# Loading the query weight second, moving two small steps to VectorE, and new instruction orders in a two-layer transformer kernel

### What does this kernel compute?

```python
x = x + xattn(layernorm(x), ctx, ctx, mask, w_q, w_k, w_v, w_o, b_o)   # 32 heads of 8, 8 groups, causal
x = x + ffn_ternary(layernorm(x), w_gate, w_up, w_down, ln_weight)
x = x + wkv(w, u, layernorm(x), ctx)                                   # a scan along the sequence
x = x + ffn_fp8(layernorm(x), w_gating, w_linear)                      # gelu gate, values cast to fp8

def ffn_ternary(x, w_gate, w_up, w_down, ln_weight):
    # bit_linear: activations rounded to 8 bits by row maximum, weights to -1, 0, 1 by mean magnitude
    h = silu(bit_linear(x, w_gate)) * bit_linear(x, w_up)
    h = ln_weight * (h * rsqrt(mean(h * h) + 1e-6))
    return bit_linear(h, w_down)
```

### Which lines change?

Five things change. The first loads are issued in another order: the first tile of x, the query weight, the second tile of x, the context, and then the key and value weight. On ScalarE the activations that only serve to have a table loaded (`load_table`) are reduced from three to one, an Exp ahead of everything else; those behind the first copy, in the fourth stage and at the end of the list are gone. The two small steps of the mean square of stage b (`b_mean_square`) move from GpSimd to VectorE. The scale of the hidden values is computed from the maximum multiplied by the projection's scale (a new step, `b_largest_scaled`) and the root's result, in place of the maximum and the product of the two; `b_scales` becomes two instructions. All lists of calls are put in a new order; the core of them is shown, and the rest of the lists is reordered in the same manner.

```diff
@@ -244,10 +244,10 @@
         def _(sp):
 
             sp.dma_start(x_all[:, 0, :], x_in[:, 0, :]).then_inc(E["ld_x0"], 16)
+            sp.dma_start(wqT[:].rearrange("p i m -> p (i m)"), w_q).then_inc(E["ld_q"], 16)
+            sp.dma_start(x_all[:, 1, :], x_in[:, 1, :]).then_inc(E["ld_x1"], 16)
+            sp.dma_start(ctxT[:].rearrange("p i t n -> p (i t n)"), ctxT_in).then_inc(E["ld_ctx"], 16)
             sp.dma_start(wkv[:].rearrange("p i m -> p (i m)"), w_kv).then_inc(E["ld_kv"], 16)
-            sp.dma_start(ctxT[:].rearrange("p i t n -> p (i t n)"), ctxT_in).then_inc(E["ld_ctx"], 16)
-            sp.dma_start(x_all[:, 1, :], x_in[:, 1, :]).then_inc(E["ld_x1"], 16)
-            sp.dma_start(wqT[:].rearrange("p i m -> p (i m)"), w_q).then_inc(E["ld_q"], 16)
             sp.dma_start(cb[:, B_M2:B_ALL], consts_b[:, B_M2:B_ALL]).then_inc(E["ld_spread"], 16)
...
 
-            def b_mean_square(t, j):
-
-                pool.wait_ge(E["b_c2"], t + 1)
-                pool.wait_ge(E["b_ss"], 2 * t + j + 1)
-                if j == 0:
-                    G.tensor_scalar(bs[:, t, 7:8], bs[:, t, 6:7], bs[:, t, 17:18], RMS_EPS, ALU.mult, ALU.add).then_inc(E["b_v1"], 1)
-                else:
-                    G.tensor_scalar(bs[:, t, 8:9], bs[:, t, 16:17], bs[:, t, 17:18], bs[:, t, 7:8], ALU.mult, ALU.add)._wait_ge(E["b_v1"], t + 1).then_inc(E["b_v2"], 1)
-
...
             root(1, "b")
             w_take_off(1, 2)
-            w_put_on(1, 4)
             w_put_on(1, 5)
+            w_put_on(1, 6)
+            w_put_on(1, 7)
+            b_weigh(0)
             w_take_off(1, 3)
-            b_weigh(0)
-            b_mean_square(0, 0)
             w_take_off(1, 4)
-            b_mean_square(0, 1)
+            b_rms(0)
+            b_weigh(1)
+            keeps()
+            b_down_scale(0)
             w_take_off(1, 5)
-            w_put_on(1, 6)
-            b_rms(0)
             w_take_off(1, 6)
-            keeps()
-            b_mean_square(1, 0)
-            b_weigh(1)
-            b_mean_square(1, 1)
-            b_down_scale(0)
             b_rms(1)
-            w_put_on(1, 7)
             w_put_on(2, 0)
             w_take_off(1, 7)
+            root(0, "c")
             b_down_scale(1)
-            root(0, "c")
...
             c_values_now(1)
+            root(0, "d")
+            w_take_off(2, 1)
             w_take_off(2, 2)
-            root(0, "d")
-            root(1, "d")
+            w_put_on(2, 5)
             w_take_off(2, 3)
-            w_put_on(2, 5)
             w_take_off(2, 4)
             w_put_on(2, 6)
+            root(1, "d")
             w_take_off(2, 5)
             w_put_on(2, 7)
             w_take_off(2, 6)
...
             a_turn_x(0)
+            a_queries(0)
+            a_turn_x(1)
             a_keys_values(0)
             a_keys_values(1)
+            a_queries(1)
             a_turn_keys(0)
-            a_queries(0)
-            a_turn_x(1)
             a_turn_keys(1)
-            a_queries(1)
             a_turn_queries(0)
             a_turn_queries(1)
...
+            load_table(0, ACT.Exp)
             a_take_x(0)
-            load_table(2, ACT.Exp)
+            a_take_queries(0)
+            a_take_x(1)
             a_take_values(0)
+            a_take_values(1)
             a_take_keys(0)
-            a_take_values(1)
             a_take_keys(1)
-            a_take_x(1)
-            a_take_queries(0)
+            a_take_queries(1)
             a_take_keys_turned(0)
             a_take_keys_turned(1)
-            a_take_queries(1)
             a_take_queries_turned(0)
             w_add_columns(0, "ld_g")
             w_add_columns(1, "ld_u")
+            a_exp(0, 0)
             w_round(0, 0)
-            a_exp(0, 0)
             a_exp(0, 1)
-            w_round(0, 1)
             a_exp(0, 2)
             a_exp(0, 3)
-            w_signs(0, 0)
             a_exp(1, 0)
             w_add_columns(2, "ld_d")
+            w_keep()
             a_exp(1, 1)
             a_exp(1, 2)
+            a_exp(1, 3)
             a_take_heads(0)
-            a_exp(1, 3)
+            w_round(0, 1)
             w_round(1, 0)
+            w_signs(0, 0)
             w_round(1, 1)
+            w_round(2, 0)
+            a_take_heads(1)
             w_signs(0, 1)
...
             b_silu(1, 1)
-            w_keep()
             b_squares(1, 0)
+            b_squares(1, 1)
             w_signs(2, 1)
             b_take_hidden(0, 0)
-            b_squares(1, 1)
             b_take_hidden(0, 1)
             b_take_hidden(1, 0)
             b_take_hidden(1, 1)
             c_take_now(0)
             c_enter(0)
+            c_take_now(1)
             c_enter(1)
-            c_take_now(1)
             d_take(0)
             d_gelu(0, 0)
             d_gelu(0, 1)
             d_gelu(0, 2)
+            d_gelu(0, 3)
             d_take(1)
-            load_table(3, ACT.Gelu_apprx_tanh)
-            d_gelu(0, 3)
             d_gelu(1, 0)
             d_gelu(1, 1)
             d_gelu(1, 2)
             d_gelu(1, 3)
             d_out(0)
             d_out(1)
-            load_table(0, ACT.Exp)
 
         @block.vector
         def _(dve):
...
@@ -1060,7 +1045,17 @@
 
             def b_scales(t):
                 dve.wait_ge(E["w_scale"], 4)
-                V.tensor_scalar(bs[:, t, 4:6], wsq[:, 0:2], bs[:, t, 1:2], None, ALU.mult)._wait_ge(E["b_dq"], t + 1).then_inc(E["b_cu"], 1)
+                V.tensor_scalar(bs[:, t, 4:5], wsq[:, 0:1], bs[:, t, 1:2], None, ALU.mult)._wait_ge(E["b_dq"], t + 1)
+                V.tensor_scalar(bs[:, t, 5:6], wsq[:, 1:2], bs[:, t, 1:2], None, ALU.mult).then_inc(E["b_cu"], 1)
+
+            def b_mean_square(t, j):
+
+                if j == 0:
+                    dve.wait_ge(E["b_c2"], t + 1)
+                    V.tensor_scalar(bs[:, t, 7:8], bs[:, t, 6:7], bs[:, t, 17:18], RMS_EPS, ALU.mult, ALU.add)._wait_ge(E["b_ss"], 2 * t + 1).then_inc(E["b_v1"], 1)
+                else:
+                    dve.wait_ge(E["b_v1"], t + 1)
+                    V.tensor_scalar(bs[:, t, 8:9], bs[:, t, 16:17], bs[:, t, 17:18], bs[:, t, 7:8], ALU.mult, ALU.add)._wait_ge(E["b_ss"], 2 * t + 2).then_inc(E["b_v2"], 1)
 
             def b_rms_scale(t):
                 V.tensor_scalar(bs[:, t, 17:18], bs[:, t, 5:6], bs[:, t, 5:6], 1.0 / HID, ALU.mult, ALU.mult)._wait_ge(E["b_cu"], t + 1).then_inc(E["b_c2"], 1)
@@ -1088,15 +1083,20 @@
                 dve.wait_ge(E["b_hw"], t + 1)
                 V.tensor_reduce(bs[:, t, 11:12], b_hw[:, t, :], X, ALU.max, apply_absolute_value=True)._wait_ge(E["b_hwp"], t + 1).then_inc(E["b_hm"], 1)
 
+            def b_largest_scaled(t):
+                dve.wait_ge(E["b_cu"], t + 1)
+                V.tensor_scalar(bs[:, t, 18:19], bs[:, t, 11:12], bs[:, t, 5:6], None, ALU.mult)._wait_ge(E["b_hm"], t + 1).then_inc(E["b_ms"], 1)
+
             def b_hidden_scale(t):
-                dve.wait_ge(E["b_hm"], t + 1)
-                V.tensor_scalar(bs[:, t, 12:13], bs[:, t, 11:12], bs[:, t, 10:11], QUANT_EPS, ALU.mult, ALU.max)._wait_ge(E["b_f"], t + 1).then_inc(E["b_hd"], 1)
+                dve.wait_ge(E["b_ms"], t + 1)
+                V.tensor_scalar(bs[:, t, 12:13], bs[:, t, 18:19], bs[:, t, 9:10], QUANT_EPS, ALU.mult, ALU.max)._wait_ge(E["b_r"], t + 1).then_inc(E["b_hd"], 1)
 
             def b_hidden_inverse(t):
                 V.reciprocal(bs[:, t, 13:14], bs[:, t, 12:13])._wait_ge(E["b_hd"], t + 1).then_inc(E["b_hr"], 1)
 
             def b_hidden_factor(t):
-                V.tensor_scalar(bs[:, t, 14:15], bs[:, t, 13:14], bs[:, t, 10:11], Q_MAX, ALU.mult, ALU.mult)._wait_ge(E["b_hr"], t + 1).then_inc(E["b_f2"], 1)
+                dve.wait_ge(E["b_hr"], t + 1)
+                V.tensor_scalar(bs[:, t, 14:15], bs[:, t, 13:14], bs[:, t, 10:11], Q_MAX, ALU.mult, ALU.mult)._wait_ge(E["b_f"], t + 1).then_inc(E["b_f2"], 1)
 
             def b_hidden_integers(t, j):
                 part = slice(j * 512, (j + 1) * 512)
...
             statistics(0, "a", "ld_x0")
             mean_and_variance(0, "a")
+            variance(0, "a")
             a_centre(0)
-            a_keys_low(0)
-            a_values_low(0)
             statistics(1, "a", "ld_x1")
             mean_and_variance(1, "a")
+            a_centre(1)
+            masks()
+            variance(1, "a")
+            a_keys_low(0)
+            a_queries_low(0)
+            a_values_low(0)
             a_keys_low(1)
-            a_centre(1)
-            variance(0, "a")
-            variance(1, "a")
-            masks()
             a_values_low(1)
-            a_queries_low(0)
             a_queries_low(1)
+            a_take_queries_turned(1)
             w_powers(0)
-            a_take_queries_turned(1)
             w_constants(0)
             a_maxima(0, 0)
             a_maxima(0, 1)
             a_maxima(0, 2)
             a_maxima(0, 3)
+            a_spread_maxima(0)
             a_maxima(1, 0)
...
             a_low(0, 3)
-            w_powers(1)
+            a_low(1, 0)
```

(119 more changed lines are left out.)

4 lines of the change are left out of this document (2 added, 2 removed).

### Where does the old version spend its time?

How to read it: one execution, slowest core, us unless ns; L and a number is a source line. 1 busy time by engine, 2 the same in 40 slices (tenths; PEclk the granted TensorE clock), 3 DMA queues, 4 the chain that set the end, 5 groups by cost and what they waited for, 6 DMA issues and landing times.

```text
span 92.4 us, 1571 instructions; the slowest of 8 cores (88.8 to 92.4 us)
## 1 busy us (share of the span) xinstructions
PE 64.0 (69%) x490; PEld 36.8 (40%) x490; DVE 66.9 (72%) x168; ACT 49.9 (54%) x91; POOL 55.6 (60%) x94
## 2 busy tenths in 40 slices
PE   2923898659598997999678337969463907958470
PEld 1303766314344747646234014326030305845440
DVE  0300472599769999996999790985999996699960
ACT  0520617966449999886999964044004005745045
POOL 6500040019999994299899999999910820799000
PEclk9997557997555555558999995699999995799999
DMA  0888999999999300000000000000000000000003
GB/s 14 246 142 289 356 277 355 340 351 315 346 333 330 110 7 0 0 0 0 4 0 7 0 0 0 0 0 0 0 0 0 0 0 0 7 4 0 0 1 113
DMA packets 2746, 9.12 MB, mean 99 GB/s; under 512 B 433, under 2 KB 1330, under 8 KB 1970
## 3 DMA queue, kind: packets, MB, share of 16 engines
q1 hardware_dynamic: 2304, 8.82, 29.9%
q10 hardware_dynamic: 434, 0.20, 0.8%
HBM read 8.75 MB, written 0.26 MB: 98 GB/s over the span
## 4 chain that ended last, share of the span: by engine, by line
POOL 28%; DVE 24%; PE 17%; ACT 12%; issue 7%; DMA 7%; ACTq 1%; SPq 1%; POOLq 0%; DVEq 0%
POOL raw L315 8%; POOL w L320 8%; DMA ctxT<-in_ctxT 7%; ACT soft L805 4%; PE bank L468 4%; POOL b_hw L325 3%; DVE soft L1158 3%; DVE late L1143 2%; DVE soft L1017 2%; POOL keep L306 2%; PE bank L682 2%; ACT tern L813 2%; PE bank L668 2%; DVE w_const L1045 2%; POOL c_rs L287 2%
## 5 line engine op out<-in xcount | busy, mean ns | idle before, releaser
L433 PE MATMUL bank<-zeros 128*128 128x512 bf16 x70 | 21.0, 444 | 1.8 <-POOL half L270 1.8
L315 POOL TENSOR_TENSOR raw<-raw,w_const 128x256 f32<-128x256 f32 x16 | 11.0, 698 | 3.0 <-DVE w_const L1049 3.0
L433 PEld LDWEIGHTS bank<-zeros 128*128 128x128 bf16 x70 | 7.5, 111 | 10.1 <-issue 5.6
L320 POOL TENSOR_TENSOR w<-raw,w_const 128x256 bf16<-128x256 f32 x16 | 11.3, 709 | 0.1
L315 POOL TENSOR_TENSOR raw<-raw,q 128x256 f32<-128x256 f32 x8 | 5.1, 669 | 6.8 <-DVE q L1049 6.8
L820 ACT ACTIVATE raw<-raw,winv 128x1024 f32<-128x1024 f32 x6 | 6.7, 1161 | 2.3 <-DVE winv L1038 2.3
L1017 DVE TENSOR_TENSOR soft<-soft 128x512 f16<-128x512 f32 x8 | 6.4, 814 | 1.0 <-ACT soft L805 0.8
L287 POOL TENSOR_TENSOR a_rs<-a_ve,half 128x1 f32<-128x1 f32 x2 | 1.1, 584 | 8.8 <-DVE a_ve L965 8.8
L824 ACT ACTIVATE tern<-raw 128x1024 bf16<-128x1024 f32 x6 | 6.4, 1064 | 0.0
L813 ACT ACTIVATE tern<-raw 128x2048 bf16<-128x2048 f32 x3 | 5.8, 1926 | 0.9 <-DMA raw<-in_w_up 0.9
L320 POOL TENSOR_TENSOR w<-raw,q 128x256 bf16<-128x256 f32 x8 | 6.1, 772 | 0.0
(11 more groups left out here) (157 smaller groups left out, 171.0 us busy)
## 6 DMA issues: line engine op xcount, KB each, us to landing
raw<-in_w_gating SPq DMA_DIRECT2D x2, 1024.0 KB, 15.5
raw<-in_w_gate SPq DMA_DIRECT2D x1, 1024.0 KB, 12.5
raw<-in_w_up SPq DMA_DIRECT2D x1, 1024.0 KB, 15.4
raw<-in_w_down SPq DMA_DIRECT2D x1, 1024.0 KB, 17.6
raw<-in_w_linear SPq DMA_DIRECT2D x1, 1024.0 KB, 22.9
lnw<-in_ln_w SPq DMA_DIRECT2D x1, 512.0 KB, 23.7
tail<-in_w_tail SPq DMA_DIRECT2D x1, 418.0 KB, 18.6
cb<-in_consts_b SPq DMA_DIRECT2D x1, 384.0 KB, 7.7
```

The costliest lines, as they stand in the source:

```text
L315: G.tensor_tensor(raw8[:, w, part], raw8[:, w, part], magic[w][:, part], ALU.add)._wait_ge(E["w_mag"], w + 1).then_inc(E["w_add"], 1)
L320: G.tensor_tensor(w8[:, w, part], raw8[:, w, part], magic[w][:, part], ALU.subtract)._wait_ge(E["w_add"], W_PARTS * w + h + 1).then_inc(E[ ...
L433: mm(bank[at][:], zeros[:, 0:P], zeros[:], start=True, stop=True)
```

### How long did it take before?

| | before |
|---|---|
| time, median of 3 runs (lowest to highest) | 94.88 us (94.5 to 95.04) |
| the profiled execution: its own time, its span | 93.96 us, 92.4 us |
| spans of the 8 cores | 88.8 to 92.4 us |
| busy: TensorE, VectorE, ScalarE, GpSimd | 64.0, 66.9, 49.9, 55.6 us |
| chain that ended last, share by engine | GpSimd 28%, VectorE 24%, TensorE 17%, ScalarE 12%, DMA 7% |

### What was expected?

Bounds taken in turn: loads and in-order streams until 17 us, then VectorE and ScalarE, GpSimd from about 40 to 67 us. Sum: -1.0 - 1.5 + 0.2 - 0.3 = -2.6, so 92.3 us, range 90.8 to 94.2.

### Did it help?

Run time went down by 4.1%.

The changed kernel takes 90.74 us (median of 5 executions, 90.63 to 91.2) against 94.79 us for the kernel before (median of 5, 93.97 to 95.04): 4.05 us less by these medians. The ratio is 0.9592, with a 95% interval of 0.953 to 0.9653: 4.1% faster.

A forecast was written before the change was run, and what follows sets the result against it.

The forecast's parts named there:

- The front: Loads and first lists: second turn of queries 1.5 us earlier, of which ScalarE's weight rounding up to the SiLU keeps about 1.0.
- Stage b: Middle, on GpSimd: four mean-square steps leave (about 1.5 us), keep factors' 2.05 move behind tile 1's weighing; 1.5 counted, not 3.5.
- mostly gives GpSimd slack: Attention stretch: the third weight's powers, 1.75 us on VectorE, move to a later stretch; no gain of their own in the sum.
- The table load ahead of the third stage's exponentials: ScalarE: Exp is no longer loaded early, so a load falls where ScalarE idled 1.09 us; a cost of about 0.2.
- The last stages: Late: filling GpSimd's idle time between the last two roots gives 0.3 us at most, as VectorE sets the end.
- The strongest way to the other side: Late key weight makes keys hold the scores; second tile's last root waits behind six 0.65 us GpSimd pieces: 95.6 us; slower 0.07.
- The table load at the very end: End of ScalarE's list: the dropped table load ran beside the store, so dropping it gives nothing.

### Why was the prediction right in its way and too small in its size?

Forecast were 92.3 us and a gain of 2.6 us; measured were 90.74 us and 4.05 us (ratio 0.9592). The way was right. Set against the median of before that the forecast started from, 94.88 us, the ratio gives 91.0 us, inside the range of 90.8 to 94.2; the bare median of 90.74 us lies 0.06 us below it.

The main cause of the measured gain is that the ordered lists of VectorE, GpSimd and TensorE stopped holding back work that was ready, in several stretches; no single edit carries it. The undisturbed executions give the parts, each as the changed kernel (90.65 us) with one part put back: the front, that is the loads and the first lists, 91.75 us, 1.10 more; all of stage b 92.20 us, 1.55 more, and of stage b the mean square on GpSimd alone 91.69 us, 1.04 more; the lists of the last two stages 91.80 us, 1.15 more; the lists of the attention 90.97 us, 0.32 more. The front, stage b, the last stages and the attention sum to 4.1 us, against 3.9 us by the ratio. With all executions counted the losses are 1.45, 1.46 (the mean square 1.29), 1.78 and 0.22 us and sum to 4.9. The runs behind a part are two to four and come from other sessions than those of the changed kernel, so a part is good to about half a microsecond.

- **The front.** Argued was that the queries' work can run while context and key weight come, so that the second turn of the queries is 1.5 us earlier, and that ScalarE's weight rounding leaves 1.0 of it. In the profiled executions the product of the keys starts 1.45 us later (median of the cores, 7.57 to 9.02), the scores 1.93 us earlier (16.46 to 14.53) and the first SiLU 1.44 us earlier (44.61 to 43.17). Part of this is luck of one execution: in five other kernels with the new front the scores start at 15.57 to 16.26, in two others with the old one at 15.78 and 16.53. Undoing the front cost 1.10 us undisturbed and 1.45 over all executions; the front alone, put on the kernel before, brought 1.28 us by the mean span of the cores. So the 1.0 held or was somewhat small, and the runs do not say by how much. What the forecast did not price is TensorE's clock: where the first weights are waited for, the granted clock is at its lower level, 1.2 GHz, for some of the float32 products. These are the windows from 6 to 15 us, with the busy times, then granted clock, DMA share and GB/s. Kernel before, slowest core:

```profile
core 3: us, PE busy (x) PEld busy (x) DVE busy (x) ACT busy (x) POOL busy (x), PEclk, DMA share, GB/s
6.00:15.00 9.00, 5.99 (x21) 4.73 (x22) 3.14 (x15) 3.02 (x13) 1.07 (x2) 0.62 0.97 295
```

Kernel after, a core where the key weight landed early, and the slowest one, where it landed late:

```profile
core 0: us, PE busy (x) PEld busy (x) DVE busy (x) ACT busy (x) POOL busy (x), PEclk, DMA share, GB/s
6.00:15.00 9.00, 5.82 (x54) 3.89 (x56) 5.04 (x18) 5.27 (x18) 0.55 (x1) 1.00 0.99 301
...
core 1: us, PE busy (x) PEld busy (x) DVE busy (x) ACT busy (x) POOL busy (x), PEclk, DMA share, GB/s
6.00:15.00 9.00, 6.02 (x24) 4.34 (x25) 3.31 (x14) 3.59 (x15) 0.55 (x1) 0.66 0.97 291
```

Eight matmuls of the keys take 1.06 us on core 0, and 2.05 us on core 1, which idled 1.52 us ahead of them. Idle time alone does not decide it, as core 6 idled as long and ran at full speed:

```profile
10.09 1.13 PE L426 MATMUL bank<-wkv,ctxT 128*128 128x128 f32 x8 [1.56 <-DMA wkv<-in_w_kv]
```

Before, TensorE had nothing between the first turn and the keys (idle 3.15 us on the slowest core), and on seven of eight cores the product that followed the keys took 1.87 to 2.05 us instead of the 1.10 of the eighth. Now the first product of the queries stands in that gap, and the one after the keys takes 1.03 us on six cores of eight, 1.66 and 1.91 on the other two. On cores at full speed throughout, the way from the keys to the scores is 7.6 us before and 5.5 after, which is the order's part; on the other seven cores it was 8.0 to 9.9 us before, and the slower products are enough to account for that. But the new order does not secure the clock: over the five other kernels with the new front that product took 1.03 us on 13 cores of 40, and over the three profiles with the old front it took 1.10 us on 1 core of 24. How much of the front's gain is the clock's was not separated. The Trainium skill, "TensorE: Matmul & The Clock Gate", What's actually happening, says that the clock follows how busy TensorE has lately been; cores 0 and 1 agree, with full speed where the products follow each other and 0.66 of it behind the idle time, and core 6 shows that the idle time just ahead is not enough to tell.
- **Stage b.** Argued was that the mean square's four steps leave GpSimd (about 1.5 us), that the keep factors go behind the second weighing, and that only 1.5 of a possible 3.5 us counts, because the second root stays behind the keep factors. This held: all of stage b put back cost 1.55 us undisturbed, the mean square alone 1.04 us, and from the first weighing to the second tile's root GpSimd needs 10.08 to 10.41 us on the eight cores with the mean square, 8.75 or 8.76 us without. The stretch from the first SiLU to stage c's normalising fell by 2.65 us (15.72 to 13.07), 1.2 more than was counted. The first step that failed is that moving the powers of the third weight out of the attention "mostly gives GpSimd slack". The new attention order lets GpSimd begin the second weight earlier (it idles 0.63 us ahead of it in place of 2.97), and with the old attention order put back that stretch is 14.56 us, 1.49 longer. The same order takes 1.02 us back ahead of the SiLU, so the term that was put at nothing is worth 0.47 us in the trace and 0.32 us by the undisturbed times. TensorE's clock has a share in this stretch too: from 48 to 63 us the granted clock is 1.00 on all eight cores of the changed kernel and averaged 0.87 before. In the kernel with the old lists of the last two stages five cores at 1.00 took 13.07 to 13.22 us for it and three at 0.88 took 13.78 to 13.81. It does not explain the rest: at a granted clock of 1.00 the kernel with the mean square on GpSimd took 14.41 to 14.44 us, and the one with the old attention order 14.52.
- **The table load ahead of the third stage's exponentials.** Argued was a cost of 0.2 us, from an idle time of 1.09. At the step itself it is 0.48 us: the load of 1.28 us starts only when ScalarE has taken the second tile's hidden values at 59.87, and the input is ready before it ends. At the last sum it is not seen: the kernel with the old attention lists has no load there, and its way from the normalising of stage c to the last sum takes 27.70 us, against 27.74. The load alone was not tried.
- **The last stages.** The second step that failed is "Filling GpSimd's idle time between the last two roots gives 0.3 at most, as VectorE sets the end". With the old lists of the last two stages put back, the way from the normalising of stage c to the last sum is 0.90 us longer (28.64 against 27.74) and the undisturbed time 1.15 us. VectorE does set the end, and this may be why GpSimd's late work counts: two of VectorE's 128x768 steps take 0.71 and 0.69 us while GpSimd still works, and 0.34 and 0.54 us after. The new order of VectorE's own steps changed with it, and the two were not separated. From the kernel before to the changed one that way fell by 0.53 us (28.27 to 27.74), with the table load's cost in it, where the forecast had 0.1 for both terms.
- **The strongest way to the other side**, a late key weight and a last root held back by six pieces on GpSimd, for 95.6 us, was given without a sum. Its first half happened in part: the keys start 1.45 us later, and yet the scores were not later. Its second half did not: GpSimd idles 0.37 us ahead of that root on the slowest core, so the root waited for its input and not for the pieces.
- **The table load at the very end**, called worth nothing, was not tried alone; before, ScalarE ended it at 91.37 us of a span of 92.4 us, and no run contradicts the reading.

### What carries over to other kernels?

In a kernel whose engines run fixed lists, price a reordering by what stands ready behind a late input, and take the first microseconds seriously: in the changed kernel all cores need nearly the same time from the scores on, so what the first loads cost is paid to the end, and its slowest core is the one whose key weight lands last. Two small steps on a helper engine can cost more than their busy time when they stand in a chain (0.79 us for two steps of 0.61 together), so it can pay to give them to an engine that is not the one waited for. A wait that looks like slack on one engine is worth a check of what stands behind it: GpSimd's 2.97 us were not slack. A helper engine's late work may cost the engine beside it something even when nothing waits for its result. And one profile can mislead: compare all cores, and compare kernels that share the part in question.

### What was not expected of the hardware?

- On three cores of the kernel before (0, 5 and 6) the records show a granted clock of 1.00 from 6 to 15 us, while the product of the keys and the one behind it took 2.02 to 2.08 us, as on the slowest core, whose records show 0.62. Here the durations were the surer sign of the clock.
- From the scores to the last sum the eight cores of the changed kernel differ by only 0.36 us (69.23 to 69.59), while the start of the scores spreads over 2.85 us (14.25 to 17.10). In this execution the span of a core is set almost wholly by its first 17 us. It is not so in every kernel: with the old lists of the last two stages the same way takes 69.85 to 72.33 us.
- In stage b the granted clock went with the order of the work. From 48 to 63 us it is 1.00 on all eight cores of the changed kernel, and also with the front put back; with stage b put back it is 0.77 or 0.89 on every core. Only granted clocks and durations were compared, and no run changed the clock by itself.
